# Routed expert rows gathered by accumulating indirect DMAs into three DRAM sums, with six row buffers

**Profiler page.** The page is one execution under the profiler, slowest core; times in us unless marked ns, Lnnn a source line. Parts: engine busy times, 40 slices in busy tenths (PEclk is TensorE's granted clock), DMA queues, the critical chain, the costliest instruction groups (busy, mean ns, idle before and its releaser), DMA issues.

```text
span 321.0 us, 6381 instructions
## 1 busy us (share of the span) xinstructions
PE 270.3 (84%) x1759; PEld 195.9 (61%) x1760; DVE 219.0 (68%) x668; ACT 158.4 (49%) x502; POOL 171.9 (54%) x212
## 2 busy tenths in 40 slices
PE   4799998879999895979698599999999999990830
PEld 4654486725565563656246388888888888860620
DVE  1587498969989899896189236666666666660680
ACT  2412188688887864863240145555555555520040
POOL 8500004686556437777778116666665655662780
PEclk9999999999999999999799789999999999995785
DMA  8999990000000000299995515544444444302951
GB/s 228 331 348 285 195 173 7 0 0 3 0 4 2 2 0 16 63 358 329 279 329 206 146 41 144 153 134 130 134 130 116 139 137 116 82 0 95 354 166 43
DMA packets 41767, 43.48 MB, mean 135 GB/s; under 512 B 5475, under 2 KB 39567, under 8 KB 41744
## 3 DMA queue, kind: packets, MB, share of 16 engines
q1 hardware_dynamic: 37184, 34.75, 40.2%
q0 software_dynamic: 4560, 8.44, 7.9%
HBM read 29.47 MB, written 17.76 MB: 147 GB/s over the span
## 4 chain that ended last, share of the span: by engine, by line
PE 55%; DVE 18%; POOL 10%; issue 6%; DMA 5%; ACT 2%; SPq 1%; POOLq 0%; DVEq 0%
PE bank L707 18%; PE bank L721 9%; POOL sorted_rows L1322 8%; PE bank L604 6%; PE bank L694 4%; PE bank L497 4%; PE bank L615 2%; PE bank L545 2%; PE bank L714 2%; PE bank L634 2%; DVE negmax L953 2%; DMA region_q<-in_ctx_dram 2%; DVE ssum L956 2%; DVE big L860 2%; DVE res L1084 1%
## 5 line engine op out<-in xcount | busy, mean ns | idle before, releaser
L1355 POOL DMA_INDIRECT routed_rows<-region_w,dest x63 | 62.0, 984 | 51.9 <-issue 33.5
L707 PE MATMUL bank<-big,region_q 128*128 x252 | 66.5, 388 | 0.4 <-ACT region_q L1224 0.4
L707 PEld LDWEIGHTS bank<-big,region_q 128*128 128x128 f32 x252 | 48.7, 194 | 7.4 <-issue 0.8
L1224 ACT ACTIVATE region_q<-bank,nw 128x128 f32<-128x128 f32 x126 | 39.3, 364 | 14.3 <-PE bank L694 14.1
L1046 DVE TENSOR_TENSOR region_q<-bank,region_q 128x128 f32<-128x128 f32 x63 | 18.4, 291 | 38.3 <-ACT region_q L1228 38.3
L1228 ACT ACTIVATE region_q<-bank 128x128 f32<-128x128 f32 x63 | 17.5, 277 | 50.3 <-PE bank L707 50.3
L721 PE MATMUL bank<-big,region_q 128*128 x126 | 37.8, 382 | 0.0
L1322 POOL DMA_INDIRECT sorted_rows<-region_v,row_i x32 | 32.8, 1026 | 8.7 <-issue 8.7
L604 PE MATMUL bank<-big,region_q 128*128 128x512 f32 x64 | 35.4, 640 | 2.5 <-ACT region_w L1198 1.3
L1335 POOL TENSOR_TENSOR region_w<-region_w,sinv 128x512 f32<-128x512 f32 x20 | 20.9, 1043 | 19.9 <-DVE sinv L967 19.8
L1056 DVE TENSOR_SCALAR region_w<-bank,region_q 128x256 f32<-128x256 f32 x63 | 30.1, 477 | 0.0
(11 more groups left out here) (207 smaller groups left out, 540.9 us busy)
## 6 DMA issues: line engine op xcount, KB each, us to landing
big<-in_L_ffn_w_dram SPq DMA_DIRECT2D x6, 1408.0 KB, 19.4
region_q<-sorted_rows SPq DMA_DIRECT2D x63, 129.0 KB, 2.1
sorted_rows<-fill SPq DMA_DIRECT2D x1, 4128.0 KB, 32.6
big<-routed_rows SPq DMA_DIRECT2D x8, 512.0 KB, 7.3
big<-in_L_ffn_w_dram SPq DMA_DIRECT2D x3, 1280.0 KB, 12.5
res<-in_x_dram SPq DMA_DIRECT2D x2, 512.0 KB, 4.7
out_dram<-res SPq DMA_DIRECT2D x8, 128.0 KB, 2.1
routed_rows<-region_w,dest POOLq DMA_INDIRECT x63, 2.3
```

Of the source, the lines that this page charges most:

```text
L707: ins = mm(bank[2 + i % 2][:, 0:GU], xe_T[i % 2][:, c, :], big[:, c * GU:][:, bass.ds(at, GU)], start=(c == 0), stop=(c == KC - 1))
L1224: ins = a.activation(xe_T[i % 2][:, c, :], bank[i % 2][:, c * P:(c + 1) * P], ACT.Copy, scale=nw[:, c:c + 1])
L1355: g.indirect_dma_start(routed_rows[:, :], bass.IndirectOffsetOnAxis(ap=dest[:, i:i + 1], axis=0), y_e[i], None, bounds_check=last_row, oob ...
```

**Timings so far.**

| | us |
|---|---|
| time before, median of 3 | 324.6 |
| span of the profiled execution | 321.0 |
| PE busy | 270.3 |
| DVE busy | 219.0 |
| POOL busy | 171.9 |
| ACT busy | 158.4 |
| POOL L1355, the scatter of results, x63 | 62.0 |
| PE L707, gate and up, x252 | 66.5 |

**Computes.**

```python
topk_w, topk_ids = lax.top_k(scores, 4)               # 32 experts, 4 for each token
topk_w = topk_w / jnp.sum(topk_w, axis=-1, keepdims=True)
sort_idx = jnp.argsort(topk_ids.reshape(-1))
xs = jnp.take(flat, sort_idx // 4, axis=0)            # 4096 rows of 256
g, u = jnp.split(lax.ragged_dot(xs, w1, group_sizes), 2, axis=-1)
ys = lax.ragged_dot(jax.nn.silu(g) * u, w2, group_sizes)
y = jnp.zeros((T * 4, H)).at[sort_idx].set(ys)
routed = jnp.sum(y.reshape(T, 4, H) * topk_w[..., None], axis=1)
shared = jax.nn.silu(flat @ sg) * (flat @ su) @ sd
out = residual + routed + shared
x = _layernorm(x + out)                               # per token
```

**Patch.** Each result row is added to the row of its token in one of three DRAM sums, tile j in sum j mod 3, by an indirect DMA that accumulates. The sums are filled with zeros by three DMAs early in the program, have 128 rows more than there are tokens, and take the rows that don't count there (every partition has a spare row of its own). A scatter waits until the one before it in the same sum, three tiles earlier, has landed. The ring has six row buffers and six result buffers instead of eight. The final stage loads three rows of a token by three DMAs for each tile of tokens, and TensorE adds them; the additions on GpSimd and the second one on VectorE are gone.

```diff
-    RING = 8
+    RING = 6
+    SUMS = 3
...
+            for a in range(SUMS):
+                load(routed_v[a], fill[:, 0:D].unsqueeze(1).to_broadcast([P, TT + 1, D]), zeroed)
...
             for t in range(TT):
-                load(y4[t], routed_v[:, t], ld_y[t])
+                for a in range(SUMS):
+                    load(y_sums[t][:, a, :], routed_v[a][:, t, :], ld_y[t])
...
-                for k in range(2):
-                    ins = mm(bank[t % 2][:, 0:D], ident[:, :], y4[t][:, k, :], start=(k == 0), stop=(k == 1))
+                for a in range(SUMS):
+                    ins = mm(bank[t % 2][:, 0:D], ident[:, :], y_sums[t][:, a, :], start=(a == 0), stop=(a == SUMS - 1))
...
-                v.tensor_tensor(dest[:, i:i + 1], rows_in[i][:, D:D + 1], skipped[:, j:j + 1] if isinstance(j, int) else
-                                skipped[:, bass.ds(j, 1)], ALU.add)
+                v.tensor_scalar(dest[:, i:i + 1], rows_in[i][:, D:D + 1], skipped[:, j:j + 1] if isinstance(j, int) else
+                                skipped[:, bass.ds(j, 1)], spare_row[:, 0:1], ALU.add, ALU.min)
...
-                if t < TT:
-                    dve.wait_ge(sum_read, t + 1)
-                    dve.wait_ge(late_sum_ready, t + 1)
-                    v.tensor_tensor(res[:, t, :], res[:, t, :], y4[t][:, 2, :], ALU.add).then_inc(y_used, 1)
...
-            def send_back(j, i):
+            pool.wait_ge(zeroed, 16 * SUMS)
+            def send_back(j, i, r):
+                if i >= SUMS:
+                    pool.wait_ge(row_out[i - SUMS], r * 16 + 16)
+                elif not isinstance(r, int) or r > 0:
+                    pool.wait_ge(row_out[i - SUMS + RING], r * 16)
                 pool.wait_ge(e_yw, j + 1)
                 pool.nop(nofuse=True)
-                g.indirect_dma_start(routed_rows[:, :], bass.IndirectOffsetOnAxis(ap=dest[:, i:i + 1], axis=0),
-                                     y_e[i], None, bounds_check=last_row, oob_is_err=False).then_inc(row_out[i], 16)
+                g.indirect_dma_start(routed_sums[i % SUMS][:, :], bass.IndirectOffsetOnAxis(ap=dest[:, i:i + 1], axis=0),
+                                     y_e[i], None, compute_op=ALU.add).then_inc(row_out[i], 16)
...
-            for t in range(TT + 2):
-                if t < TT:
-                    pool.wait_ge(ld_y[t], 16)
-                    g.tensor_tensor(y4[t][:, 2, :], y4[t][:, 2, :], y4[t][:, 3, :], ALU.add).then_inc(late_sum_ready, 1)
-                if t >= 2:
-                    inverse_std(0, final_mv, t - 1, at=t - 2).then_inc(final_rstd, 1)
+            for t in range(TT):
+                inverse_std(0, final_mv, t + 1, at=t).then_inc(final_rstd, 1)
```

More of the change, by code:

```diff
@@ L74, in decoder_layer @@
     sorted_rows = nc.dram_tensor("sorted_rows", [E * T, ROW], F32, kind="Internal").ap()
-    routed_rows = nc.dram_tensor("routed_rows", [TOP * T, D], F32, kind="Internal").ap()
+    routed_sums = [nc.dram_tensor(f"routed_sum{a}", [T + P, D], F32, kind="Internal").ap() for a in range(SUMS)]
     first_rows = sorted_rows.rearrange("(e t) c -> t e c", e=E)[0:P]
-    routed_v = routed_rows.rearrange("(k t p) d -> p t k d", k=TOP, p=P)
+    routed_v = [a.rearrange("(t p) d -> p t d", p=P) for a in routed_sums]
     with ExitStack() as stack:
@@ L124, in decoder_layer @@
         act_T = [take(P) for _ in range(2)]
-        y4 = [big[:, t * TOP * D:(t + 1) * TOP * D].rearrange("p (k d) -> p k d", k=TOP) for t in range(TT)]
+        y_sums = [big[:, t * SUMS * D:(t + 1) * SUMS * D].rearrange("p (a d) -> p a d", a=SUMS) for t in range(TT)]
         region_w = sb("region_w", [P, 3072])
@@ L170, in decoder_layer @@
         tile_id = sb("tile_id", [P, 1])
+        spare_row = sb("spare_row", [P, 1])
         warm = sb("warm", [P, 1])
@@ L242, in decoder_layer @@
         ld_y = [sem(f"ld_y{t}") for t in range(TT)]
-        late_sum_ready = sem("late_sum_ready")
-        sum_ready, sum_read, y_used, final_stats = sem("sum_ready"), sem("sum_read"), sem("y_used"), sem("final_stats")
+        zeroed = sem("zeroed")
+        sum_ready, sum_read, final_stats = sem("sum_ready"), sem("sum_read"), sem("final_stats")
         final_mv, final_rstd, final_ready, stored = sem("final_mv"), sem("final_rstd"), sem("final_ready"), sem("stored")
@@ L776, in _ @@
             for t in range(TT):
-                pe.wait_ge(ld_y[t], 16)
+                pe.wait_ge(ld_y[t], 16 * SUMS)
                 if t >= 2:
                     pe.wait_ge(sum_read, t - 1)
-                for k in range(2):
-                    ins = mm(bank[t % 2][:, 0:D], ident[:, :], y4[t][:, k, :], start=(k == 0), stop=(k == 1))
+                for a in range(SUMS):
+                    ins = mm(bank[t % 2][:, 0:D], ident[:, :], y_sums[t][:, a, :], start=(a == 0), stop=(a == SUMS - 1))
                 ins.then_inc(sum_ready, 1)
@@ L1088, in _ @@
                 if t < TT:
-                    dve.wait_ge(y_used, t + 1)
+                    dve.wait_ge(sum_read, t + 1)
                     v.bn_stats(stats[:, t, :], res[:, t, :]).then_inc(final_stats, 1)
@@ L1274, in _ @@
             g.iota(tile_id[:, :], [[0, 1]], base=0, channel_multiplier=1, allow_small_or_imprecise_dtypes=True)
+            g.iota(spare_row[:, :], [[0, 1]], base=T, channel_multiplier=1, allow_small_or_imprecise_dtypes=True)
             link(g.affine_select(headmask[:, :], headmask[:, :], [[-HD, HG]], ALU.is_ge, 0.0, base=0, channel_multiplier=1))
@@ L1325, in number_rows @@
                 pool.wait_ge(bank_full, SEND_FREE[i])
-                g.iota(send[:, 2 * i:2 * i + 2, :, D], [[P, 2], [T, TOP]], base=2 * i * P, channel_multiplier=1,
+                g.iota(send[:, 2 * i:2 * i + 2, :, D], [[P, 2], [0, TOP]], base=2 * i * P, channel_multiplier=1,
                        allow_small_or_imprecise_dtypes=True).then_inc(dest_ready, 1)
@@ L1349, in _ @@
                 sort_rows(t)
-            last_row = pool.to_reg(TOP * T - 1)
-            def send_back(j, i):
+            pool.wait_ge(zeroed, 16 * SUMS)
[4 more added lines that the diff above has]
+                    pool.wait_ge(row_out[i - SUMS + RING], r * 16)
                 pool.wait_ge(e_yw, j + 1)
                 pool.nop(nofuse=True)
-                g.indirect_dma_start(routed_rows[:, :], bass.IndirectOffsetOnAxis(ap=dest[:, i:i + 1], axis=0),
-                                     y_e[i], None, bounds_check=last_row, oob_is_err=False).then_inc(row_out[i], 16)
-            with pool.Fori(0, ROUNDS) as r:
+                g.indirect_dma_start(routed_sums[i % SUMS][:, :], bass.IndirectOffsetOnAxis(ap=dest[:, i:i + 1], axis=0),
+                                     y_e[i], None, compute_op=ALU.add).then_inc(row_out[i], 16)
+            for i in range(RING):
+                send_back(i, i, 0)
+            with pool.Fori(1, ROUNDS) as r:
                 for i in range(RING):
-                    send_back(r * RING + i, i)
+                    send_back(r * RING + i, i, r)
             for i in range(REST):
-                send_back(ROUNDS * RING + i, i)
-            for t in range(TT + 2):
-                if t < TT:
-                    pool.wait_ge(ld_y[t], 16)
-                    g.tensor_tensor(y4[t][:, 2, :], y4[t][:, 2, :], y4[t][:, 3, :], ALU.add).then_inc(late_sum_ready, 1)
-                if t >= 2:
-                    inverse_std(0, final_mv, t - 1, at=t - 2).then_inc(final_rstd, 1)
+                send_back(ROUNDS * RING + i, i, ROUNDS)
+            for t in range(TT):
+                inverse_std(0, final_mv, t + 1, at=t).then_inc(final_rstd, 1)
 _INS = ['x', 'ctx_1024', 'fside_BxSx2_0', 'L0_attn_Wq', 'L0_attn_Wk', 'L0_attn_Wv', 'L0_attn_Wo', 'L0_xattn_Wq', 'L0_xattn_Wkv',
```

**After the run.** Slower: a run takes 11.9% more time than it did.

The changed kernel takes 362.65 us (median of 4 runs, 362.45 to 363.32) against 324.45 us before (median of 4): 1.119 of the time before, 95% interval 1.114 to 1.124. It is slower by 38.2 us.

A forecast was written before the change was run, and what follows sets the result against it. The prediction took TensorE to bound the expert stage at 1.62 us a tile. It summed 324.6 + 27 (late rows) - 4 (final stage) + 1 (last scatter) to about 348 us, range 336 to 362.

The forecast's parts named there:

- The late rows: Expert stage: with six buffers rows come 0.95 us late; half, 0.48 us, is added to each of 57 tiles, 27 us.
- the accumulating scatters beside the row loads: Expert stage: the scatters' wait taken as hidden; their extra traffic may delay the row loads, with no size given.
- their chain: Expert stage: a scatter's wait for the one three tiles earlier; 6.3 us available, plain landing 2.3 us, taken as hidden.
- The prediction's only slow case for the scatters: Expert stage: an accumulating scatter of over 6.3 us sets the step; at 7 us, near 360 us; no chance of its own.
- The final stage: Final stage: without additions on GpSimd and VectorE, three quarters of the bytes but 24 loads instead of 8: 4 us less.
- the wait for the last scatters: After the expert stage: the last accumulating scatter gives back about 1 us of the final stage's gain.

**Why the prediction was wrong, and what it had right.**

**The main cause.** The kernel is slower because with a ring of six row buffers the row loads arrive after TensorE wants them, in 44 of the 63 tiles. Six buffers alone, in the kernel before, took it from 323.26 to 347.61 us; twelve buffers in the changed kernel took it from 362.65 to 336.07 us. So the ring is worth 24 to 27 us of the 38. The rest comes from the accumulating scatters. With six buffers they act on the same wait, as beside them the row loads land 0.4 us later: without the addition the changed kernel took 348.57 us, 14.1 us less.

**The late rows: right in mechanism, too large in size.** The prediction read 1.35 us of slack against 2.3 us for issue and landing, halved the 0.95 us since the lead spans two steps, and put 0.48 us on each of 57 tiles, 27 us. With six buffers alone the expert stage grew by 20.9 us, 0.37 us for each. Both parts of the way round the ring were a little shorter than read from the kernel before: on average 1.73 instead of 1.90 us from the transposes' start to the end of the weighting, and 2.26 instead of 2.3 us from there to the next transposes. Those 0.2 us, halved, are the 0.1 us a tile that was too much.

**The failed step: the accumulating scatters beside the row loads, "I take it as hidden, but its extra traffic may delay the row loads".** The prediction put nothing into the sum for the additions in the expert stage. It costed only their chain, the wait of a scatter for the one three tiles earlier in the same sum: three steps of 2.1 us against a landing of 2.3 us or more. That chain was indeed loose: the scatters landed in 3.8 us, and none started less than 1.35 us after the landing of the one three tiles earlier. But with six buffers the way of the row loads had no slack left, so any delay there counts in full, divided by two. The loads landed in 2.4 us in place of 2.0 (six buffers alone, or scatters without the addition), which is 0.2 us a tile and over 57 tiles an estimated 11 us; removing the addition alone took 12.8 us off the stage (137.1 to 124.3). The number of rows counts for little: with 4096 rows added instead of 8064, 0.35 of the 0.42 us on this way stayed. The prediction's only slow case for the scatters was one that takes over 6.3 us and sets the step itself; that is not what happened.

The page "DMA: Bandwidth & Descriptors" of the Trainium skill, section "Issuing engines are not separate DMA queues", says that transfers started by different engines run on the same 16 DMA engines and interleave. The trace agrees: when GpSimd's queue went from 17.9% to 44.8% of the engines between 200 and 280 us, SyncE's loads on another queue landed in 2.4 instead of 2.0 us.

**A small term left out: the row numbers.** The kernel with six buffers and scatters without the addition still had 4.4 us more in the stage than six buffers alone (124.3 against 119.9). The computation of the row numbers takes 0.27 instead of 0.16 us and lies on the same way, which is 0.12 us longer there (1.85 against 1.73 us), half of it over 57 tiles an estimated 3 us. The other part of the way, with the spare rows in it, is 0.03 us longer (2.29 against 2.26 us), an estimated 1 us.

**Not priced: GpSimd's own time.** The prediction put in no longer time on GpSimd for a scatter, 0.98 us before. With the addition it is 1.55 us, and 1.86 us with the gap to the next one, above the 1.62 us of a step in the kernel before. At six buffers that is hidden, as the step is 2.2 us. With twelve buffers it is what keeps the changed kernel 12.8 us behind the one before (336.07 against 323.26): TensorE was back at 99.1 us for the stage, but the last scatter started 18.3 us after the last weighting, where it was 2.1 us before. That is 16 us more, of which part comes back in the final stage and at the end of the program.

**The final stage: about the forecast gain, from another place.** Without the additions on GpSimd and VectorE the prediction expected 4 us less, and 4.8 us came, but 3.6 of them by luck. From the first load of the sums to the last store's issue it became only 1.2 us less (20.7 to 19.4): the tiles of tokens come 1.29 us apart where most came 1.71 us apart in the kernel before, but the first of them is reached no sooner (6.1 us after the first load in both), and TensorE now sets the pace with three products for each. The timeline of the final stage in the changed kernel, and below it the same addition in the kernel before:

```profile
347.52 0.42 DVE L1082 TENSOR_TENSOR res<-res,bank 128x256 f32<-128x256 f32 x1 [0.41 <-PE bank L786]
...
348.82 0.42 DVE L1082 TENSOR_TENSOR res<-res,bank 128x256 f32<-128x256 f32 x1 [0.40 <-PE bank L786]
...
350.11 0.42 DVE L1082 TENSOR_TENSOR res<-res,bank 128x256 f32<-128x256 f32 x1 [0.40 <-PE bank L786]
```

```profile
303.57 0.40 DVE L1077 TENSOR_TENSOR res<-res,bank 128x256 f32<-128x256 f32 x1
...
305.28 0.41 DVE L1077 TENSOR_TENSOR res<-res,bank 128x256 f32<-128x256 f32 x1
...
306.98 0.41 DVE L1077 TENSOR_TENSOR res<-res,bank 128x256 f32<-128x256 f32 x1
```

The other 3.6 us came at the very end of the program, which the prediction had not counted on; its cause is not known (see the last section). Against both stands the wait for the last scatters, 3.5 us longer where 1 us was forecast: the last one starts 1.9 us later behind the last weighting (4.0 against 2.1 us), and from its start to the first load of the sums it is 1.5 us longer (3.9 against 2.3 us).

**The sum put right.** 324.5, plus 21 for the ring, plus 13 for the addition's delay of the loads, plus 4 for the longer way and the spare rows, plus 3.5 for the last scatters, minus 4.8 at the end, gives 361 us; measured were 362.65. The 3.7 us by which the stage began later in the profiled execution are not in it.

**What to carry to other kernels.**

A ring's slack is read as a round trip: from the moment its last user frees a buffer, through issue and landing, to the moment the pipeline wants the next contents, compared with the steps between. Once that trip is the pace of a loop, everything on it counts, even traffic of another engine's queue; so a second change must be priced against the slack the first one leaves, not against the slack before. On what these runs show, an accumulating indirect DMA is to be priced three times: its time on the issuing engine against the loop's step, its landing against the wait for the same sum, and its load on the DMA engines against what others load there.

**What the runs showed that was not expected.**

- An accumulating scatter of 128 rows of 1 KB holds GpSimd for 1.55 us, a plain one for 0.95 to 0.98 us, whether all rows are sent or those out of bounds are left out. The software queue counts 10608 packets with the addition and 4560 without, 96 more for each of the 63 scatters, and it is the same with 4096 rows as with 8064.
- The end of the program is shorter by 3.3 to 3.6 us in all three kernels whose scatters add. SyncE's waits of the changed kernel and of the one without the addition:

```profile
SPq L80 <- PEq L80: 1.8, 1, 1.8
```

```profile
SPq L80 <- PEq L80: 5.3, 1, 5.3
```

  The kernel before and the one with six buffers alone have 5.3 us there too, the other two that add 1.7 and 2.0 us. What the end waits for was not found.
- With late row loads the steps come in pairs of unlike length: in the changed kernel the transposes start at 241.76, 243.47, 246.44 and 247.98 us. Two steps are one way round, and the time is not shared out evenly between them.
